# Feed-forward products of two of eight chunks in each of two stages made in fp32 on GpSimd

**Trace summary.** One profiled execution on the slowest core, in us unless ns is written; L12 is line 12 of the kernel. 1 busy time (PEld: TensorE's weight loads), 2 busy tenths in 40 slices (PEclk: granted clock), 3 DMA queues, 4 the chain that ended last, 5 costly groups with the idle time before them and its releaser, 6 DMA issues.

```text
span 524.3 us, 9626 instructions
## 1 busy us (share of the span) xinstructions
PE 411.0 (78%) x3759; PEld 235.4 (45%) x3759; DVE 357.3 (68%) x720; ACT 306.8 (59%) x436; POOL 179.9 (34%) x296
## 2 busy tenths in 40 slices
PE   1478969999999999999999999888899750104883
PEld 0134544474563663753754745644444310001683
DVE  5185782986976966958949852340366799799684
ACT  2142654676765865866766666443376995395472
POOL 5035245156065174273383160220100233000197
PEclk9969998999999999999999999999999995555997
DMA  2700001001010010010010100000000000000023
GB/s 81 230 1 1 0 11 42 1 11 43 1 32 23 1 32 21 1 36 18 4 42 10 33 20 11 3 20 3 1 1 0 1 0 1 0 0 0 1 61 101
DMA packets 17255, 11.77 MB, mean 22 GB/s; under 512 B 2861, under 2 KB 15162, under 8 KB 17210
## 3 DMA queue, kind: packets, MB, share of 16 engines
q1 hardware_dynamic: 17210, 11.16, 7.2%
HBM read 5.91 MB, written 2.10 MB: 15 GB/s over the span
## 4 chain that ended last, share of the span: by engine, by line
PE 35%; DVE 30%; ACT 15%; POOL 9%; issue 5%; SPq 3%; DMA 2%; POOLq 0%; DVEq 0%; ACTq 0%
PE ps L487 33%; DVE mx L1630 7%; ACT x3T_all L875 5%; ACT arena L875 4%; POOL rr L1193 3%; DVE arena L1636 3%; DVE lnst L1366 3%; DVE nm L1517 2%; DVE trio L1416 2%; ACT work L875 2%; ACT x_all L875 2%; DMA x_all<-in_x 2%; POOL n2t L1205 2%; DVE mixed L1394 2%; DVE arena L1412 2%
## 5 line engine op out<-in xcount | busy, mean ns | idle before, releaser
L875 ACT ACTIVATE arena<-ps 128x512 f32<-128x512 f32 (+4 forms) x129 | 95.8, 748 | 72.1 <-PE ps L487 66.5
L487 PE MATMUL ps<-selT,identb 128*128 128x512 bf16 x278 | 72.4, 400 | 23.9 <-DVE arena L1641 23.1
L487 PE MATMUL ps<-x3T_all,wT 128*128 128x512 f32 x160 | 76.5, 610 | 7.6 <-ACT arena L875 6.5
L1190 POOL TENSOR_TENSOR ve<-mv,power_c 128x4 f32<-128x4 f32 x40 | 10.1, 252 | 187.4 <-DVE mv L1372 187.4
L875 ACT ACTIVATE work<-arena,qi 128x1536 int16<-128x1536 f32 x32 | 48.7, 1565 | 24.5 <-DVE qi L1618 14.0
L1630 DVE TENSOR_REDUCE mx<-arena 128x1 f32<-128x1536 f32 x32 | 55.2, 1744 | 8.9 <-ACT arena L875 8.9
L1517 DVE TENSOR_REDUCE nm<-ps 128x8 bf16<-128x512 f32 x64 | 42.8, 688 | 21.4 <-PE ps L487 20.9
L487 PEld LDWEIGHTS ps<-selT,identb 128*128 128x128 bf16 x278 | 27.4, 102 | 55.8 <-issue 34.4
L487 PEld LDWEIGHTS ps<-x3T_all,wT 128*128 128x128 f32 x160 | 28.0, 189 | 42.3 <-issue 28.7
L1193 POOL TENSOR_TENSOR rr<-ve,power_c 128x4 f32<-128x4 f32 x40 | 42.6, 1066 | 0.0
L487 PE MATMUL ps<-arena,work 64*64 64x256 f32 x512 | 35.0, 389 | 3.9 <-ACT arena L875 3.1
(11 more groups left out here) (150 smaller groups left out, 791.5 us busy)
## 6 DMA issues: line engine op xcount, KB each, us to landing
work<-in_ctx SPq DMA_DIRECT2D x8, 256.0 KB, 3.0
arena<-work SPq DMA_DIRECT2D x64, 32.0 KB, 1.8
arena<-k_bf SPq DMA_DIRECT2D x64, 16.0 KB
out_dram<-x_tok SPq DMA_DIRECT2D x4, 256.0 KB, 2.3
out_dram<-n2t SPq DMA_DIRECT2D x4, 256.0 KB, 2.3
x_all<-in_x SPq DMA_DIRECT2D x1, 256.0 KB, 2.9
arena<-in_L_attn_f_kw SPq DMA_DIRECT2D x1, 256.0 KB, 3.0
arena<-in_L_attn_f_vw SPq DMA_DIRECT2D x1, 256.0 KB, 3.0
```

The source lines that it names most:

```text
L487: return pe.matmul(o, lhsT, rhs, start=start, stop=stop, skip_group_check=True)
L875: return nc.scalar.activation(o, i, func, bias=bias, scale=scale)
```

**Starting point.**

| what | value |
|---|---|
| median of 3 runs | 524.13 us (523.82 to 526.57) |
| profiled execution, own time | 526.05 us |
| its span in the trace | 524.3 us |
| PE (TensorE) busy | 411.0 us, 78% |
| DVE (VectorE) busy | 357.3 us, 68% |
| ACT (ScalarE) busy | 306.8 us, 59% |
| POOL (GpSimd) busy | 179.9 us, 34% |

**Computes.**

```python
def act_qdq(x):
    qmax = 2.0 ** (ACT_BITS - 1) - 1.0
    scale = jnp.maximum(jnp.max(jnp.abs(x)) / qmax, 1e-12)
    return jnp.clip(jnp.round(x / scale), -qmax - 1.0, qmax) * scale
def fixed_qdq_u16(x):
    scale = 1.0 / 65536.0
    return jnp.clip(jnp.round(x / scale), 0.0, 65535.0) * scale
...
x = act_qdq(x)
up = act_qdq(x @ lpbq_dequant(w_up).T)
gate = act_qdq(x @ lpbq_dequant(w_gate).T)
sig = fixed_qdq_u16(jax.nn.sigmoid(gate))
gate = act_qdq(gate * sig)
o = act_qdq(gate * up)
return o @ lpbq_dequant(w_down).T
```

**Change tried.** Chunks 3 and 6 of both products go from VectorE to GpSimd, in fp32 and in place in the large buffers. For them ScalarE adds a large constant (12582912), which leaves a whole number in an fp32 value; in the first stage this is one instruction more for each of the chunks, in the second it stands in the place of the int16 rounding. GpSimd subtracts the constant, with one instruction for each operand, and multiplies the two; in the first stage it also adds the constant to the scaled sigmoid. The maxima of all chunks stay on VectorE, and those of the second stage are taken two chunks behind the product instead of one. The new semaphores' declarations are left out below.

```diff
--- before.py
+++ after.py
...
@@ -360,6 +369,16 @@
         shift = sb("shift", [P, SLOTS, NT])
 
         TOPS = [DEN[:, 0:P]] + [ST[0][:, 0:P]] * 4
+
+        SIG_ON_POOL, OUT_ON_POOL = (3, 6), (3, 6)
+
+        def on_pool(chunks, n):
+
+            return sum(c <= n for c in chunks)
+
+        def on_dve(chunks, n):
+
+            return n - on_pool(chunks, n)
 
         def hidden_of(buf, n):
 
@@ -861,7 +880,7 @@
             for k in range(2, 4):
                 maxima_of_all(k)
             pe.wait_ge(s.u_sb, CH)
-            pe.wait_ge(s.o1, CH - 1)
+            pe.wait_ge(s.o1, on_dve(OUT_ON_POOL, CH - 1))
             keep_busy(16, RA)
             maxima_of_all(4)
             keep_busy(14, RA)
@@ -1106,19 +1125,33 @@
 
             def rounded_gate(n):
                 f(hidden_of(q16, n), hidden_of(G, n), ACT.Identity, scale=qi[:, 1:2]).then_inc(s.g16, 1)
+                if n in SIG_ON_POOL:
+                    f(hidden_of(G, n), hidden_of(G, n), ACT.Identity, bias=magic_c[:, :],
+                      scale=qi[:, 1:2]).then_inc(s.gate_steps, 1)
 
             def sigmoid(n, b):
                 act.wait_ge(s.g16, n)
                 if n > 2:
-                    act.wait_ge(s.sig16, n - 2)
+                    if n - 2 in SIG_ON_POOL:
+                        act.wait_ge(s.gs_pool, on_pool(SIG_ON_POOL, n - 2))
+                    else:
+                        act.wait_ge(s.sig16, on_dve(SIG_ON_POOL, n - 2))
                 f(hid[b], hidden_of(q16, n), ACT.Sigmoid, scale=qs[:, 1:2]).then_inc(s.gsig, 1)
 
             def rounded_gated(n):
-                f(hidden_of(q16, n), hidden_of(G, n), ACT.Identity, scale=qi[:, 3:4]).then_inc(s.gs16, 1)
+                if n in OUT_ON_POOL:
+                    f(hidden_of(G, n), hidden_of(G, n), ACT.Identity, bias=magic_c[:, :],
+                      scale=qi[:, 3:4]).then_inc(s.gs_steps, 1)
+                else:
+                    f(hidden_of(q16, n), hidden_of(G, n), ACT.Identity, scale=qi[:, 3:4]).then_inc(s.gs16, 1)
 
             def rounded_up(n, b):
+                if n in OUT_ON_POOL:
+                    f(hidden_of(U, n), hidden_of(U, n), ACT.Identity, bias=magic_c[:, :],
+                      scale=qi[:, 2:3]).then_inc(s.up_steps, 1)
+                    return
                 if n > 2:
-                    act.wait_ge(s.o1, n - 2)
+                    act.wait_ge(s.o1, on_dve(OUT_ON_POOL, n - 2))
                 f(u16[b], hidden_of(U, n), ACT.Identity, scale=qi[:, 2:3]).then_inc(s.u16, 1)
 
             def rounded_product(n, b):
@@ -1284,10 +1317,32 @@
             run_turns(pool, turn, first_turn)
 
             def rounded_sigmoid(n, b):
+                if n > 2:
+                    pool.wait_ge(s.gs, on_dve(SIG_ON_POOL, n - 2))
                 pool.wait_ge(s.gsig, n)
-                if n > 2:
-                    pool.wait_ge(s.gs, n - 2)
                 g.tensor_scalar(s16[b], hid[b], SIG_STEPS, 1.0, ALU.mult, ALU.mult).then_inc(s.sig16, 1)
+
+            def gated_on_pool(n, b):
+                done = on_pool(SIG_ON_POOL, n)
+                pool.wait_ge(s.gate_steps, done)
+                g.tensor_scalar(hidden_of(G, n), hidden_of(G, n), MAGIC, 1.0, ALU.subtract, ALU.mult).then_inc(s.gate_whole, 1)
+                pool.wait_ge(s.gsig, n)
+                g.tensor_scalar(hid[b], hid[b], SIG_STEPS, MAGIC, ALU.mult, ALU.add).then_inc(s.sig_steps, 1)
+                pool.wait_ge(s.sig_steps, 2 * done - 1)
+                g.tensor_scalar(hid[b], hid[b], MAGIC, 1.0, ALU.subtract, ALU.mult).then_inc(s.sig_steps, 1)
+                pool.wait_ge(s.gate_whole, done)
+                pool.wait_ge(s.sig_steps, 2 * done)
+                g.tensor_tensor(hidden_of(G, n), hid[b], hidden_of(G, n), ALU.mult).then_inc(s.gs_pool, 1)
+
+            def gate_times_up_on_pool(n):
+                done = on_pool(OUT_ON_POOL, n)
+                pool.wait_ge(s.up_steps, done)
+                g.tensor_scalar(hidden_of(U, n), hidden_of(U, n), MAGIC, 1.0, ALU.subtract, ALU.mult).then_inc(s.up_whole, 1)
+                pool.wait_ge(s.gs_steps, done)
+                g.tensor_scalar(hidden_of(G, n), hidden_of(G, n), MAGIC, 1.0, ALU.subtract, ALU.mult).then_inc(s.gs_whole, 1)
+                pool.wait_ge(s.up_whole, done)
+                pool.wait_ge(s.gs_whole, done)
+                g.tensor_tensor(hidden_of(G, n), hidden_of(G, n), hidden_of(U, n), ALU.mult).then_inc(s.o1_pool, 1)
 
             def finish(n, b):
                 rstd(4, n, 4 + b)
@@ -1296,7 +1351,12 @@
                 normalise(4, n, out_tok[b], y5_tok[b], s.n5, 4 + b, range(2, NT))
 
             for n in range(1, CH + 1):
-                rounded_sigmoid(n, n % 2)
+                if n in SIG_ON_POOL:
+                    gated_on_pool(n, n % 2)
+                else:
+                    rounded_sigmoid(n, n % 2)
+            for n in OUT_ON_POOL:
+                gate_times_up_on_pool(n)
             for n in range(1, CH + 1):
                 finish(n, n % 2)
 
@@ -1625,19 +1685,19 @@
                 dve.wait_ge(s.qx1, n)
                 v.tensor_scalar(x3T_all[:, now], x3T_all[:, now], MAGIC, qs[:, 0:1], ALU.subtract, ALU.mult).then_inc(s.qx2, 1)
 
-            def amax(buf, k, ready, done, n):
-                dve.wait_ge(ready, n)
+            def amax(buf, k, ready, done, n, nth=None):
+                dve.wait_ge(ready, n if nth is None else nth)
                 v.tensor_reduce(mx[:, k, n - 1:n], hidden_of(buf, n), AX.X, ALU.max,
                                 apply_absolute_value=True).then_inc(done, 1)
 
             def gated(n, b):
 
-                dve.wait_ge(s.sig16, n)
+                dve.wait_ge(s.sig16, on_dve(SIG_ON_POOL, n))
                 v.tensor_tensor(hidden_of(G, n), s16[b], hidden_of(q16, n), ALU.mult).then_inc(s.gs, 1)
 
             def gate_times_up(n, b):
-                dve.wait_ge(s.gs16, n)
-                dve.wait_ge(s.u16, n)
+                dve.wait_ge(s.gs16, on_dve(OUT_ON_POOL, n))
+                dve.wait_ge(s.u16, on_dve(OUT_ON_POOL, n))
                 v.tensor_tensor(hidden_of(G, n), hidden_of(q16, n), u16[b], ALU.mult).then_inc(s.o1, 1)
 
             def product(n, b):
@@ -1663,23 +1723,38 @@
             v.tensor_scalar(gn[:, 0:1], qs[:, 1:2], 1.0 / SIG_STEPS, None, ALU.mult).then_inc(s.gained, 1)
             for n in range(1, 4):
                 amax(U, 2, s.u_sb, s.u_max, n)
+            def maximum_gated(n):
+                if n in SIG_ON_POOL:
+                    amax(G, 3, s.gs_pool, s.gs_max, n, on_pool(SIG_ON_POOL, n))
+                else:
+                    amax(G, 3, s.gs, s.gs_max, n, on_dve(SIG_ON_POOL, n))
+
+            def maximum_product(n):
+                if n in OUT_ON_POOL:
+                    amax(G, 4, s.o1_pool, s.o1_max, n, on_pool(OUT_ON_POOL, n))
+                else:
+                    amax(G, 4, s.o1, s.o1_max, n, on_dve(OUT_ON_POOL, n))
+
             for n in range(1, CH + 1):
-                gated(n, n % 2)
+                if n not in SIG_ON_POOL:
+                    gated(n, n % 2)
                 if n + 3 <= CH:
                     amax(U, 2, s.u_sb, s.u_max, n + 3)
                 if n > 1:
-                    amax(G, 3, s.gs, s.gs_max, n - 1)
+                    maximum_gated(n - 1)
                 if n == CH - 1:
                     scale(2, s.u_max)
-            amax(G, 3, s.gs, s.gs_max, CH)
+            maximum_gated(CH)
             dve.wait_ge(s.gained, 1)
             scale_of_steps(3, s.gs_max, gn[:, 0:1], 1)
             v.tensor_scalar(gn[:, 1:2], qs[:, 3:4], qs[:, 2:3], None, ALU.mult).then_inc(s.gained, 1)
             for n in range(1, CH + 1):
-                gate_times_up(n, n % 2)
-                if n > 1:
-                    amax(G, 4, s.o1, s.o1_max, n - 1)
-            amax(G, 4, s.o1, s.o1_max, CH)
+                if n not in OUT_ON_POOL:
+                    gate_times_up(n, n % 2)
+                if n > 2:
+                    maximum_product(n - 2)
+            maximum_product(CH - 1)
+            maximum_product(CH)
             dve.wait_ge(s.gained, 4)
             scale_of_steps(4, s.o1_max, gn[:, 1:2], 4)
             product(1, 1)
```

More of the change, by code:

```diff
@@ L193, in __init__ @@
         self.sig16 = new("sig16")
+        self.gate_steps = new("gate_steps")
+        self.gate_whole = new("gate_whole")
+        self.sig_steps = new("sig_steps")
+        self.gs_pool = new("gs_pool")
+        self.gs_steps = new("gs_steps")
+        self.gs_whole = new("gs_whole")
+        self.up_steps = new("up_steps")
+        self.up_whole = new("up_whole")
+        self.o1_pool = new("o1_pool")
         self.gs = new("gs")
```

**Effect.**

| | before | after |
|---|---|---|
| median | 524.3 us (523.82 to 526.57, 5 runs) | 549.95 us (548.95 to 556.4, 5 runs) |
| span in the trace | 524.3 us | 554.6 us |
| POOL busy | 179.9 us | 241.0 us |
| DVE busy | 357.3 us | 356.5 us |
| first stage (third maximum of `up` to last maximum of the gated product) | 414.06 to 454.91: 40.9 us | 419.35 to 473.38: 54.0 us |

The account below looks back on a forecast made before the run. VectorE was taken to set the pace; its 7 us saved would be lost to slow GpSimd, later ScalarE work and held products. Stages 2.9 and 3.9 us longer, mostly taken as +6 us, gave 530.0 us, range 525.5 to 534.0.

Parts of the forecast that it names:

- the waits and the holding that were forecast: Both stages: VectorE meets ScalarE's copies and sigmoids 1.5 to 3 us later; GpSimd's product holds its products 2 to 3 us.
- the price of GpSimd's constant operations: Both stages: 1.47 us each, so a chunk costs GpSimd about 8 us in the first stage, 6.5 in the second.
- VectorE sets the pace: Both stages, from 400 us on: maxima are 28.5% of the chain of waits, its two products 12.5% and 5.0%.
- The 7 us taken from it: Two products leave VectorE in each stage, 4 x 1.7 = about 7 us of its work; all maxima stay.
- Price of GpSimd's product: A GpSimd product of 1536 takes 3.6 to 4.0 us, by three times the 1.34 us of a 512-wide one.
- ScalarE's extra instruction delays the copies of `up`: Chunks 3 and 6: one rounding more on ScalarE, so later copies of `up` and sigmoids come 1.5 to 3 us later.
- VectorE's products are held while GpSimd works: Both stages: GpSimd's long product holds VectorE's products of chunks 4 and 7, by 2 to 3 us each.
- The sum: Stepping the engines through with holding: first stage ends about 2.9 us later, second another 3.9; most taken, +6 us, 530.0 us.

Follow-up runs that it names:

- the kernel with four forms: Changed kernel with constant taken off differently: gate add then multiply, sigmoid multiply then subtract, `up` add alone, gated kept (subtract then multiply); 545.83 us, one execution.

**Why the prediction was wrong.**

The direction was right, and the waits and the holding that were forecast exist, but they are the small part: about 6 us were forecast and 25.65 came. The main cause of the slowdown is that GpSimd's subtraction of a constant from a 128x1536 fp32 tile takes 5.38 us, and there are eight of them. Written as a multiplication by 1.0 and an addition of minus the constant (the fast form below), with nothing else changed, each takes 1.47 us where no VectorE product is already under way (2.9 us at most where one is), and the kernel takes 531.16 us instead of 549.95. So 18.8 of the 25.65 us come from the subtraction alone; by the ratios to the kernel before, each on its own chip, it is 1.0488 against 1.0103 (1.0043 to 1.0164), some 20 us.

- **Step that failed: the price of GpSimd's constant operations.** The prediction gave all of them 1.47 us, from the instruction that makes the integer sigmoid, which is of the same width but multiplies twice. The one that adds the constant did keep near that (1.65 us, and 2.34 where it began inside a VectorE product); the eight that subtract it did not. A chunk was put at about 8 us of GpSimd in the first stage and 6.5 in the second; it took 5.39 + 1.65 + 5.38 + 3.42 = 15.8 us and 5.59 + 5.87 + 3.43 = 14.9 us. The kernel before has no GpSimd instruction that subtracts a constant, so no row of it had this price. It did show that the price per column can differ: GpSimd's layer norm instruction, which adds and then multiplies with a value per partition, took 447 ns for 128 columns, 3.5 ns a column with its start, against 1.0 ns for the integer sigmoid. That is not the same cause, as addition and multiplication with constants took 1.47 us for 1536 columns; but it was a reason for a wider range.
- **VectorE sets the pace: true before, no longer after.** Besides the waits that it had before, it stood idle for 16.0 us of the 54.0 us of the first stage (4.28 and 6.84 of them directly for the integer sigmoid behind GpSimd's product, another 4.9 for ScalarE's copies of `up`) and 9.3 us of the 39.6 us of the second (two waits of 3.32 and 3.59 us for GpSimd's products). The 7 us taken from it were real, and bought waiting.
- **Price of GpSimd's product: near, a little high.** 3.6 to 4.0 us by three times a 512-wide tensor operation, which is a subtraction of two tensors; measured 3.42.
- **ScalarE's extra instruction delays the copies of `up`: right in kind.** With the fast form VectorE waited 1.23, 0.62 and 1.16 us for them in the first stage; ahead of the last of these ScalarE had also waited 1.11 us for GpSimd's product to free a buffer. The 2.42 us for the rounding of chunk 4 in the second stage are another thing: ScalarE has no instruction more there, VectorE comes sooner.
- **VectorE's products are held while GpSimd works: right that they are, in part wrong by what.** GpSimd's long product was to hold chunks 4 and 7 in both stages, by 2 to 3 us each. With the fast form it did so in the second stage, by 2.1 and 1.8 us, and in the first it held none; there GpSimd's instructions of 1.47 us held the products of chunks 2, 4 and 5, and its product of chunk 6 was itself lengthened to 4.75 us. With the fast form the first stage had four of them at 2.55 to 2.92 us against two at 2.7 to 2.9 before, and the second stage three at 2.17 to 3.87 us against none. The Trainium skill, in "SBUF — State Buffer", section "SBUF: two separate sides", says that a VectorE operation with two inputs in SBUF and a GpSimd operation that reads SBUF take a shared port in turn, for the whole instruction. The fast operations agree with it: one that took 1.47 us had the product behind it end 1.6 us later. The subtractions of 5.38 us do not: products that began well inside one ended 0.30 us behind it.
- **The sum.** Stepped through with 1.47 us, the stages came out 2.9 and 3.9 us longer, and the forecast was 530.0 us. With instructions that do take 1.47 us they were 2.1 and 3.5 us longer, and the kernel took 531.16 us. So the steps behind the price came out near in the sum, in the first stage partly by luck, as the holding there came from other instructions; the price did not.

How far GpSimd's price reaches the end: the eight subtractions took 43.9 us and in the fast form 14.8, 29.2 us less of its work, and 18.8 us of them reached the end. In the first stage 13.0 us more of idle VectorE, less 2.0 us of holding, make the 11.1 us between the slow and the fast form; in the second 6.9 us more idle and 0.6 us more holding make nearly the 7.7 us. With the first stage put back on VectorE and the second as changed, the kernel took 538.21 us against 525.63 before the change, and the second stage 39.3 us, so the second carries its own share; the share of the first is the rest.

**What to carry to other kernels.**

Take the price of a GpSimd instruction from a row with the same pair of operations and the same kind of operands, not only the same width: here a subtraction cost 3.7 times what an addition of the negative cost, each paired with a multiplication, for the same numbers. Leaving the multiplication by 1.0 away did not help: the addition alone took 4.31 us. Where no such row exists, the dearest GpSimd row of a similar kind sets a cautious upper end: here the layer norm's 3.5 ns a column would have given 5.4 us, and that this is so near the subtraction's price is luck. Work moved to an idle engine that feeds a busy one in program order has to fit in the busy one's time for that chunk, and here the two engines also lengthened each other: VectorE's product took up to 3.96 us inside GpSimd's instructions of the changed kernel, instead of 1.74.

**What the runs showed of the hardware.**

Durations of GpSimd's tensor-scalar on 128x1536 fp32, in place: multiply then add 1.47 us, add then multiply 1.47 us, subtract then multiply 5.38 us, multiply then subtract 5.38 us, an addition alone 4.31 us. The last began 0.35 us before a VectorE product ended; the subtraction that began so took 0.2 us more than its 5.38, so alone it would take 4.1 us, by estimate. The subtraction was tried in no other width or type, and only with constants. Why the single operation is slower than the pair is open, and so is why a subtraction is slow. The Trainium skill, in "GPSIMD Engine Reference", section "Engine selection", calls one-input elementwise work on GpSimd roughly line-rate. The pairs of multiplication and addition agree with that, at 0.96 ns a column, against 1.13 ns of VectorE's own one-input maxima (1.74 us); at 3.5 ns a column the subtraction does not, nor the addition alone at 2.8 ns, and here the measurement decides.

The second unexpected thing is how a VectorE product behaves inside a slow GpSimd instruction. Timeline of the kernel with four forms:

```profile
442.60 5.38 POOL L1332 TENSOR_SCALAR trio<-trio 128x1536 f32<-128x1536 f32 x1
442.86 5.42 DVE L1696 TENSOR_TENSOR arena<-work 128x1536 f32<-128x1536 uint16 x1
```

The product ended 0.30 us behind GpSimd's instruction (448.28 against 447.98), and so did two that began 2.4 and 3.7 us before the end of a slow one in the changed kernel. With a fast one, the product that began 0.16 us after its start ended 1.6 us behind its end, nearly its full 1.74 us. One that began 1.15 us before the end of a slow one (485.19 in the changed kernel) took 1.76 us and was not lengthened at all. So inside a slow instruction the product seems to get most of its work done but to end only behind it; that reading is not tested. It differs from the rule of a port held for the whole instruction, which the Trainium skill states in "SBUF — State Buffer", section "SBUF: two separate sides", and here the measurement decides. It works the other way too: a GpSimd instruction of 1.47 us that began 0.35 us after the start of a VectorE product (441.75 against 441.40 in the changed kernel) took 2.74 us.
